# Layer 0: two of four score banks get their masks one group earlier, ahead of the V product

### Which function is being tuned?

```python
h = jnp.maximum(_layernorm(x, axis=-1), 0.0)
x = x + _L0_gnn_ref(h, adj, adj, ...)
...
scores = jnp.einsum('bhsd,bhtd->bhst', q, k) * SCALE
mask = jnp.concatenate([jnp.broadcast_to(STATIC[None], (Bn, 6, S, S)),
                        (ray_mask | EYE)[:, None], (attack_mask | EYE)[:, None]], axis=1)
scores = jnp.where(mask, scores, jnp.float32(-1000000000.0))
attn = jax.nn.softmax(scores, axis=-1)
out = jnp.einsum('bhst,bhtd->bhsd', attn, v)
out = out.transpose(0, 2, 1, 3).reshape(Bn, S, D)
return out @ Wo.T + bo
```

### Which lines change?

With two tiles of heads (`NT == 2`, layer 0 alone) the masks of banks 0 and 1 of group g-1 are laid in step g, behind the transposes of tile 1 and ahead of the V product of group g-2. Step g+1 then begins with the masks of banks 2 and 3 alone. The wait for `y_ready`, which guards PSUM bank 3, moves from the start of the step to the early masks, and asks for the output of the same step's `e`. The number of mask products stays as it was. Layer 1 has one tile and keeps its order.

```diff
+                EARLY_MASKS = 2 if NT == 2 else 0
-                def mask_bank(hp):
+                def mask_bank(of, hp):
-                    u, bank = c2.slot, B_S + hp
+                    u, bank = of.slot, B_S + hp
...
                     known(pe, probT_ready, c2.back(1))
-                    if direct:
-                        after(pe, y_ready, c2.back(2))
-                    for hp in range(HPC):
-                        mask_bank(hp)
+                    for hp in range(EARLY_MASKS, HPC):
+                        mask_bank(c2, hp)
...
                 if direct and c2.exists(groups):
                     transpose_prob(weighted, weighted_ready, 1)
+                if EARLY_MASKS and b1.exists(groups):
+
+                    known(pe, shifted_ready, c2, 1)
+                    known(pe, mask_ready, b1)
+                    after(pe, y_ready, e)
+                    for hp in range(EARLY_MASKS):
+                        mask_bank(b1, hp)
                 if c2.exists(groups):
```

### What did one profiled run look like?

One profiled execution on the slowest core, in us unless ns is written; L12 is line 12 of the kernel. 1 busy time (PEld: TensorE's weight loads), 2 busy tenths in 40 slices (PEclk: granted clock), 3 DMA queues, 4 the chain that ended last, 5 costly groups with the idle time before them and its releaser, 6 DMA issues. The chain is left out here.

```text
span 1880.5 us, 75019 instructions
## 1 busy us (share of the span) xinstructions
PE 1821.2 (97%) x31280; PEld 1739.5 (93%) x31280; DVE 1276.4 (68%) x2919; ACT 886.5 (47%) x1997; POOL 652.2 (35%) x841
## 2 busy tenths in 40 slices
PE   7999999799999899999999999999999889999998
PEld 7899999799999799999999999999999889999997
DVE  6777777577767545555565555555555569999997
ACT  5777777455555523333333333333333335555554
POOL 3565665222222110000000000000000068999897
PEclk9999999899999999999999999999999999999999
DMA  3322322443323211011111011110111012222222
GB/s 108 88 74 85 85 75 79 123 138 91 97 85 101 90 30 37 24 33 32 34 34 29 28 29 34 34 34 23 32 31 34 19 47 78 68 68 78 76 68 64
DMA packets 149459, 113.65 MB, mean 60 GB/s; under 512 B 43008, under 2 KB 148864, under 8 KB 149376
## 3 DMA queue, kind: packets, MB, share of 16 engines
q1 hardware_dynamic: 149376, 112.46, 20.6%
HBM read 78.87 MB, written 33.55 MB: 60 GB/s over the span
## 5 line engine op out<-in xcount | busy, mean ns | idle before, releaser
L281 POOL TENSOR_TENSOR ln_rstd<-ln_var_eps,minus_half 128x2 f32<-128x2 f32 x128 | 91.3, 713 | 979.6 <-DVE ln_var_eps L274 976.9
L188 PE MATMUL banks<-ln_hT_hi,square_w_hi_held 128*128 128x256 f32 x512 | 152.4, 298 | 3.9 <-DVE square_w_lo_held L675 3.2
L299 ACT ACTIVATE ln_h<-ln_x,ln_shift,ln_rstd 128x256 f32<-128x256 f32 x256 | 140.0, 601 | 25.0 <-DVE ln_shift L288 18.7
L188 PE MATMUL banks<-ln_hT_hi,l_g_w_hi 128*128 128x256 f32 x512 | 148.6, 290 | 2.5 <-PEq L2081 2.5
L1782 ACT ACTIVATE l_cat_hi<-banks 128x512 fp32r<-128x512 f32 x128 | 66.3, 603 | 172.7 <-PE banks L1986 172.7
L188 PE MATMUL banks<-l_wh_w_hi,ln_hT_hi 128*128 128x256 f32 (+1 forms) x512 | 145.2, 284 | 0.0
L188 PE MATMUL banks<-l_cat_hi,l_aw_hi 128*128 128x256 f32 x512 | 145.1, 283 | 0.0
L189 PE MATMUL banks<-ln_hT_lo,square_w_hi_held 128*128 128x256 f32 x512 | 143.6, 281 | 0.0
L190 PE MATMUL banks<-ln_hT_hi,square_w_lo_held 128*128 128x256 f32 x512 | 143.4, 280 | 0.0
L190 PE MATMUL banks<-ln_hT_hi,l_g_w_lo 128*128 128x256 f32 x512 | 142.5, 278 | 0.0
L190 PE MATMUL banks<-l_wh_w_hi,ln_hT_lo 128*128 128x256 f32 (+1 forms) x512 | 142.5, 278 | 0.0
(11 more groups left out here) (231 smaller groups left out, 6392.2 us busy)
## 6 DMA issues: line engine op xcount, KB each, us to landing
hidden<-y SPq DMA_DIRECT2D x96, 256.0 KB, 2.1
ln_x<-hidden SPq DMA_DIRECT2D x96, 256.0 KB, 2.7
x_res<-hidden SPq DMA_DIRECT2D x96, 256.0 KB, 2.9
ln_x<-x SPq DMA_DIRECT2D x32, 256.0 KB, 2.8
x_res<-x SPq DMA_DIRECT2D x32, 256.0 KB, 3.0
out<-y SPq DMA_DIRECT2D x32, 256.0 KB, 2.1
l_adj_u<-adj SPq DMA_DIRECT2D x96, 16.0 KB, 2.3
l_stage_attn<-L_attn SPq DMA_DIRECT2D x4, 256.0 KB, 3.2
```

The lines of the kernel that those rows point to most:

```text
L188: nc.tensor.matmul(out, lhs(lh), rhs(rh), start=start, stop=False, skip_group_check=True)
L281: self.nc.gpsimd.tensor_tensor(self.rstd[:, g.slot], self.var_eps[:, g.slot], self.core.minus_half[:, 0:PAIRS], ALU.pow).then_inc(self.rst ...
L299: last = self.nc.scalar.activation(self.h[:, u, p, :], self.x[:, u, p, :], ACT.Relu, bias=self.shift[:, u, p:p + 1], scale=self.rstd[:, u, ...
```

### How long did it take before?

| what | before |
|---|---|
| median of 3 runs | 1881.68 us |
| lowest, highest | 1880.18, 1883.77 us |
| the profiled execution, its time | 1882.32 us |
| the profiled execution, its span | 1880.5 us |
| its mean granted TensorE clock | 0.988 |
| PE busy | 1821.2 us (97%) |
| DVE busy | 1276.4 us (68%) |
| ACT busy | 886.5 us (47%) |
| POOL busy | 652.2 us (35%) |

### What was predicted before the run?

TensorE was taken to bound layer 0, in steps of about 10 us; 31 groups at 0.20 us take 6.2 us off 1881.7, predicting 1875.5 us, with a range of 1872.5 to 1880.0 us.

### Did it help?

Change in run time: -0.24%.

| what | before | after |
|---|---|---|
| median of 20 runs each | 1881.82 us | 1877.58 us |
| lowest, highest | 1877.92, 1886.3 us | 1873.83, 1881.42 us |
| ratio, 95% interval | | 0.9976 (0.9969 to 0.9984) |
| the profiled execution, its time | 1882.32 us | 1880.35 us |
| its span | 1880.5 us | 1878.6 us |

The change made the kernel faster by 0.24%, or 4.2 us, with an interval of 3.0 to 5.8 us (0.16% and 0.31% of 1882 us). In the two traces layer 0's last scores start 5.69 us sooner: 0.40 us at the first scores, and the rest step by step. The page as a whole hardly shows it, since the sums of busy time are those of four layers (PE 97% in both).

A forecast was written before the change was run, and what follows sets the result against it.

The forecast's parts named there:

- The main cause: Layer 0, V product: its second half waits for ScalarE's copy of tile 1; 0.27 us lost, 0.20 called idle; the masks move there.
- The second half: Layer 0, V product: since the copy does not depend on the masks, it should still start 1.43 us after the transposes.
- The moved work: Layer 0, TensorE: four fixed-mask matmuls, 0.24 us from start to start, bring the next step's scores up to 0.24 us sooner.
- 0.20 us a group, 6.2 us in all: Layer 0: gain taken per group, below the full 0.24 us; 31 groups give 6.2 us off 1881.7.
- The reason given for taking less than 0.24: Layer 0, V product: the first half may now end a little too late for the copy; so 0.20 us a group.
- the discount: Layer 0: taking 0.20 us a group where the full price of the moved masks was 0.24 us.
- The scores, the softmax and the weighting: Layer 0: they lie between the same TensorE instructions as before, so their slack does not change.
- The new wait: Layer 0, early masks: waits for this step's y, which ends about 0.9 us ahead of the masks, so costs nothing.
- The way to the other side: Layer 0: moved wait and two extra mask/f32 changes cost 0.35 us against 0.24, giving 1885 us; slower by over 0.2%: 0.06.

### Why was the prediction right, and which of its terms were off?

- **The main cause.** Before the change, TensorE stood idle in every step of layer 0 between the halves of the V product, while ScalarE copied the transposed probabilities of tile 1. The first half took 0.85 us to the next start, and the same work behind it 0.58. The four fixed-mask matmuls now fill that time, the idle time put down to the copy is 0 (4.7 us in 28 steps before), and the step fell from 9.98 to 9.81 us. Three runs hold this up. With only the wait for y moved the step took 9.99 us and the kernel 1881.67 us, unchanged. With the same masks ahead of the transposes that feed the copy, the hole stayed open with its 0.20 us, the step took 10.20 us and the kernel 1888.76 us, slower. With the masks between the halves the step took 9.85 us, 0.04 us more than with the change, and the kernel had the ratio 0.9976, the same as the change.
- **The second half was forecast to start 1.43 us after the transposes, as before.** It can be told only as a sum, since the halves have merged into one row: the masks behind the V product start 2.04 us after the transposes, against 2.03 before. The forecast held within that 0.01 us.
- **The moved work was priced at 0.24 us, by the distance between two starts.** With the four matmuls left out altogether (heads 0, 1, 4 and 5 are then not masked) the step took 9.80 us, so 0.18 us was all there was to gain, and 0.21 us in the steps whose transposes did not come late. The start-to-start distance of one row is not the price of that row. Of the gap of 0.03 us to those 0.21, 0.02 are that the masks which remain take 0.34 us to the scores by themselves and took 0.32 behind the other four. The changed kernel got 0.17 of the 0.18 us.
- **I took 0.20 us a group, 6.2 us in all.** It measured 0.17 us a group, and 5.69 us up to the last scores of layer 0. In the steps whose transposes of tile 1 do not come late it measured 0.21 us (9.97 to 9.76). The missing 0.04 us are the late steps of the next point. The reason given for taking less than 0.24, a first half that ends too late for the copy, shows as 0.01 us at most. So the discount came near its size by luck.
- **The scores, the softmax and the weighting were said to keep their slack.** This step failed, and its cost is small. Before, the transposes of tile 1 started late (7.47 us after the scores and not 7.37 to 7.40) in 2 of 20 steps, because they waited for GpSimd's weighting; after the change they did in 10 of 21, and such a step took 9.87 us and not 9.76. That is 0.05 us a step, of which 0.01 us was there before. With one bank laid early only 2 of 21 steps were late, and the step fell by 0.11 us; with the second bank it fell by 0.06 us more, though by 0.11 us again in the steps that were not late. With the four matmuls left out 6 of 20 steps were late as well, so it does not take early masks to have more of them. In every late step of the kernel after, ScalarE's second exponential, which feeds the weighting, starts at 4.70 us and not at 4.61. What delays it in some steps and not in others stays open.
- **From 5.7 us at the end of layer 0 to the 4.2 us measured.** Both lie in the interval of 3.0 to 5.8 us. In the two traces 1.50 us go between the last scores of layer 0 and the first masks of layer 1, which took 24.52 us before and 26.02 us after. TensorE is partly idle there, and its granted clock was 0.72 and 0.67. In the other traces it took 25.40 us at 0.73 with one bank early, 23.16 us at 0.78 with only the wait moved, 23.35 us at 0.78 with the masks ahead of the transposes, 23.28 us at 0.78 with them between the halves, 23.47 us at 0.85 with the fixed masks left out, and 24.10 us at 0.86 with the wait for y ahead of the transposes. So the stretch varies by more than the difference, with early masks too, and the clock alone does not order these times: 24.10 us went with the highest clock. Behind it the trace after took 2.3 us more than the one before, up to the end, in layers that the change does not touch; so these two executions differ by only 1.9 us in all, where the medians differ by 4.2. That all this evens out over many runs is likely, and not shown.
- **The new wait was said to cost nothing.** Nothing can be seen: y ended 1.01 us ahead of the masks in the step read, and with the wait alone in the new place the kernel had the ratio 0.9998.
- **The way to the other side** was that extra changes between mask and other matmuls cost more than the hole holds. Such a cost exists, and the prediction was wrong to say that the rows show none. In the trace of the kernel before, two of the mask matmuls with 128 columns take 0.05 or 0.06 us to the next two (292.43, 292.49, 292.54 us) and 0.15 us to the scores (292.69 us). The four moved masks take 0.34 us ahead of the V product, where they took 0.24 us. But it falls into the hole. In the open it would have won: with the masks ahead of the transposes the kernel was 0.37% slower.

### What carries over to other kernels?

Look for a consumer that waits in the middle of its own work, and put independent work between the producer's last instruction and the consumer. The same work ahead of the producer only makes everything later: here the two places lie four transposes apart, and one made the kernel 0.24% faster and the other 0.37% slower, where two more changes between forms of matmul also stood in the open. Price a move by leaving the work out, since that is all that it can bring (0.18 us here, not the 0.24 between starts). Then look for the next wait in single steps and not in means: here the shorter step made the transposes wait for GpSimd in 10 of 21 steps, and that took 0.04 us of the gain.

### What did the runs show of the hardware?

Short runs of small matmuls have a cost at their edges. The same four mask matmuls take 0.24 us from start to start when other mask matmuls of the same form (128*64 in the rows) follow, and 0.34 us when the V product (64*32) or transposes (128*128) follow. In the kernel after, the weight loads show this as idle time called issue. The timeline of PEld (weight loads) in one step:

```profile
305.00 0.42 PEld L905 LDWEIGHTS banks<-constants_sb,l_weighted 128*128 128x128 f32 x4
305.59 0.14 PEld L846 LDWEIGHTS banks<-static_mask,ident_bf 128*64 128x64 bf16 x4 [0.17 <-issue]
305.93 1.00 PEld L989 LDWEIGHTS banks<-l_probT,l_v 64*32 64x32 f32 x64 [0.20 <-issue]
```

Such gaps of 0.17 and 0.20 us stand at the two changes of form that surround the early masks. Behind the long V product the rows mark none, though 0.09 us lie between its last weight load and the next. The kernel before had one such edge between the transposes and the V product, the kernel after has two, and the kernel with the masks ahead of the transposes has three in the same part of the step. That last one is 0.22 us slower a step than before, with the same matmuls. A wait in TensorE's stream is not the cause: with the wait for y taken from between the transposes and the masks, they still started 0.58 us after the transposes with 0.17 us of idle weight load. The Trainium skill, in "TensorEngine Tiling (Array Packing)", section Key Properties, says that changing the tiling mode, and not just the tile, drains TensorE. The rows at these short runs agree, with about 0.10 us more for the mask matmuls where another form follows; behind the V product next to nothing is seen (0.58 us for its second half, where half of 1.09 us is 0.55). At the mask matmuls the data type changes at the same place, so the two were not told apart there. From the transposes to the V product both are f32, and the kernel before shows the same 0.17 us. Four transposes take 0.44 us there when other transposes follow (309.62 to 310.06 us) and 0.58 us when the V product follows (310.06 to 310.64 us). The transposes from its timeline of PE, then the weight loads of the V product:

```profile
309.62 0.60 PE L307 MATMUL banks<-constants_sb,ln_h 128*128 128x128 f32 x4
310.06 0.65 PE L905 MATMUL banks<-constants_sb,l_weighted 128*128 128x128 f32 x4
...
310.63 0.49 PEld L982 LDWEIGHTS banks<-l_probT,l_v 64*32 64x32 f32 x32 [0.17 <-issue]
```
